# Loading the states and wo on ScalarE's queue, subtracting wk's low part on VectorE, and warming TensorE from zeros made on chip

## Chip, cores and metric

One Trainium2 chip, all 8 cores. Each core takes one batch row of x and runs the same program; there is no traffic between the cores. The time is that of the slowest core, in microseconds (us) of the device.

## What is computed

For each batch row (1024 tokens of 128 features), with xn the layer-normalised x, the output is x + attention(xn) + ffn(xn). The attention is a chunked fast-weight recurrence over 16 heads; the ffn is a mixture of 8 experts with a top-p router.

```python
q = silu(x @ Wq.T); k = silu(x @ Wk.T); v = x @ Wv.T         # 16 heads of 64
lr = sigmoid(x @ Wlr.T) * BASE_LR; wd = sigmoid(x @ Wbeta.T) * BASE_WD   # means over chunks of 64 tokens
def step(W_in, W_out):                                        # one chunk, every head
    p_q = softmax(q @ W_in);  o = p_q @ W_out
    p = softmax(k @ W_in);    a = v @ W_out;   s = sum(p * a)
    W_in  = wi * W_in  - li * grad_in(k, -(p * a - p * s))
    W_out = wo * W_out - lo * grad_out(-p, v)
out = x + o @ Wo.T + sum_e gate_e * (relu(xn @ W1[e] + b1) @ W2[e] + b2)
```

## The kernel before

The program is written by hand for each engine, with semaphores between them. After a preamble it runs 66 slots (`SLOTS`); a slot handles a unit, which is one chunk of 64 tokens and one quad of 4 heads. Chunk by chunk and quad by quad, slot r does the products z (from `w_in` and q, k) and the output map (from `w_outT` and `wo_s`) of its unit, and the learning steps of the units before. The projections and the experts' products are put between.

Products that need more precision than float32r gives are made as three: each weight is split into `hi`, the part rounded to float32r, which ScalarE copies (`split_hi`, L458), and `lo`, the rest, which is a subtraction (`split_lo`: L401 on GpSimd, L912 on VectorE). The same is done with the transposed xn (`xnT_hi` L463, `xnT_lo` L912). The weights come in pieces of 128x512 (256 KB), numbered n: 0, 1, 2 are the first halves of wq, wk, wv, 3, 4, 5 the second halves, and 6 onwards the experts' w1. `VECTOR_SPLITS` says how many pieces VectorE subtracts (piece 0), and GpSimd does the rest.

**The preamble**, which the change touches:

- SyncE issues the loads (L350, L360, L367): half of x, wq, wk, wv, four pieces of the state w_in, wq's second half, four pieces of the state w_out, the second halves of wk and wv, wo, and then w1, w2 and the rest. ScalarE issues `front_s` (identity, rate and router weights, biases; 164 KB) and `row_s` (selectors; 72 KB).
- VectorE normalises in links (`layernorm(0, n)`, n from 0 to 8). Links 0 to 3 make mean and variance (L881 to L892). Behind link 3 it does `split_lo(0)`. GpSimd guesses 1/sqrt in `guess_rstd` (L395), links 4 to 7 (L895 to L901) do a Newton step on the guess, and link 8 writes xn, four tiles of 128x128 (L907). `xn_ready` counts two halves.
- ScalarE does `split_hi(0..2)`, the two `xnT_hi`, scales w_in (L538), then two tanh (L503), two copies of xnT (L470), `split_hi(3)`, a third tanh and `split_hi(4)`.
- GpSimd does `split_lo(1)` to `split_lo(4)` as soon as their hi parts are there.
- TensorE waits for `front_s`, does `WARM_UP` = 4 products of 328 columns on the identity, transposes xn in two parts (L621), and projects q and k of the first three pairs of heads (`project_qk`, bank b_proj or b_up). Then slot 0 begins with the products into b_zm.

A float32 product shows in the trace as two matmul instructions, so the 4 of the warm-up are 8.

What slot 0 waits for on TensorE:

```python
eng.wait_ge(qk_ready, step * PAIRS + 2 * k + 2)
if r < QUADS:
    eng.wait_ge(w_in_set, 1)
    eng.wait_ge(w_out_load, 16 * 4)
    eng.wait_ge(wo_load, 16)
```

Of the kernel before, what the change touches and what calls it, by code (L numbers as in the profile page):

```python
# [11 lines left out]
P = 128  # L12
# [7 lines left out]
def build(nc, x, wqT, wkT, wvT, w1, w2, b2, front_pack, row_pack, state_pack, woT, out):  # L20
# [3 lines left out]
    PAIRS = HD // P  # L24
# [20 lines left out]
    with ctx:  # L45
# [103 lines left out]
        front_load = sem("front_load")  # L149
        row_load = sem("row_load")  # L150
        split_load = [sem(f"split_load{n}") for n in range(6 + E)]
        w_in_load = sem("w_in_load")
        w_out_load = sem("w_out_load")
        wo_load = sem("wo_load")
        out_load = sem("out_load")
        consts_set = sem("consts_set")
        zeros_set = sem("zeros_set")
        w_in_set = sem("w_in_set")
# [70 lines left out]
                 for w, parts in ((wqT, wq_s), (wkT, wk_s), (wvT, wv_s))]  # L229
        SPLIT += [(w1[e], [t[:, e] for t in w1_s]) for e in range(E)]  # L230
        QKV_SPLITS = 6
        VECTOR_SPLITS = 1


        W_IN_SCALE, QK_SCALE = 0.5, 2.0


        WARM_UP = 4
        FIRST_PAIRS = 3
        FFN_SLOT = 3  # L240
        PROJ_SLOT = 3
# [98 lines left out]
        @block.sync  # L340
        def _(eng):
            def load_x(g):
                eng.dma_start(res[:, g * GT:(g + 1) * GT],
                              x[g * GTOK:(g + 1) * GTOK].rearrange("(t p) d -> p t d", p=P)).then_inc(x_load[g], 16)

            def load_weights(n):

                if n >= LANDED + RING:
                    eng.wait_ge(lo_rest_ready, n - RING - VECTOR_SPLITS + 1)
                eng.dma_start(raw(n), SPLIT[n][0]).then_inc(split_load[n], 16)  # L350

            load_x(0)
            for n in range(3):
                load_weights(n)
            def load_state(i, loaded):

                for s, rows in halves():
                    for h in range(2):
                        slots, pairs = slice(h, PAIRS, 2), slice(s ^ h, PAIRS, 2)
                        eng.dma_start(states[rows, i, slots], state_pack[rows, i, pairs]).then_inc(loaded, 16)  # L360

            load_state(0, w_in_load)
            load_weights(3)
            load_state(1, w_out_load)
            for n in (4, 5):
                load_weights(n)
            eng.dma_start(wo_s[:], woT).then_inc(wo_load, 16)  # L367
            for n in range(6, LANDED + RING):
                load_weights(n)
            eng.wait_ge(zeros_set, 1)  # L370
            for dst, src in ((w2_s[:], w2.rearrange("e (t f) d -> f e t d", f=P)), (b2_s[0:E], b2)):
                eng.dma_start(dst, src).then_inc(out_load, 16)
            load_x(1)
            for n in range(LANDED + RING, len(SPLIT)):
                load_weights(n)


            for tile in range(TILES):
                step, t = divmod(tile, 2)
                eng.wait_ge(y_used, (step + 1) * 2 * E - 1 + t)  # L380
                eng.wait_ge(attn_added, tile + 1)
                eng.dma_start(out[tile * P:(tile + 1) * P], res[:, tile]).then_inc(out_stored, 16)
            eng.wait_ge(out_stored, 16 * TILES)

        @block.gpsimd
        def _(eng):
            eng.memset(minus_half[:], -0.5).then_inc(consts_set, 1)
            eng.memset(b2_s[:], 0.0).then_inc(zeros_set, 1)
            eng.memset(gateT[:], 0.0).then_inc(zeros_set, 1)
            eng.wait_ge(consts_set, 1)  # L390

            def guess_rstd(g):

                eng.wait_ge(ln_chain, g * LN_LINKS + 4)
                eng.tensor_tensor(rstd[:], var_eps[:], minus_half[:], ALU.pow).then_inc(rstd_guess, 1)  # L395

            def split_lo(n):

                _, parts = SPLIT[n]
                eng.wait_ge(hi_ready, n + 1)  # L400
                eng.tensor_tensor(parts[1], raw(n), parts[0].bitcast(F32), ALU.subtract)\  # L401
                    .then_inc(lo_rest_ready, 1)

            def gates(g, n):

                eng.wait_ge(gate_chain, g * GATE_LINKS + n)
                if n == 6:

                    op = eng.tensor_tensor(eq[:].rearrange("p t i j -> p t (i j)"), eq[:].rearrange("p t i j -> p t (i j)"),
                                           tri_s.unsqueeze(1).broadcast_to([P, GT, E * E]), ALU.mult)  # L410
                if n == 7:
                    op = eng.tensor_tensor(gt[:], gt[:], eq[:], ALU.add)
                if n == 8:
                    op = eng.tensor_tensor(eq[:], gt[:], prob[:].unsqueeze(2).broadcast_to([P, GT, E, E]), ALU.mult)
                op.then_inc(gate_chain, 1)

            guess_rstd(0)
            for n in range(VECTOR_SPLITS, QKV_SPLITS - 1):
                split_lo(n)

            for slot in range(SLOTS):
                if learns(r := slot - 1):

                    step, c, k, _, _ = unit_of(r)
                    bs = slice(2 * k, 2 * k + 2)
                    if c == 0 and k == 0 and step % 2 == 0:
                        eng.wait_ge(rates_ready, step // 2 + 1)
                    eng.wait_ge(a_mm, r + 1)
                    eng.tensor_tensor(states[:, 0:2, bs], states[:, 0:2, bs],  # L429
                                      wd_s[:, :, bs, step * SC + c].unsqueeze(3).broadcast_to([P, 2, 2, CHUNK]),  # L430
                                      ALU.mult).then_inc(decayed, 1)
                if live(r := slot):

                    eng.wait_ge(erec_ready, r + 1)

                    if r >= 2 * QUADS:
                        eng.wait_ge(attn_mm, attended(r))
                    eng.tensor_tensor(pz[:, r // QUADS % 2, r % QUADS], ez[:, r % 2], erec[:, r % 2].unsqueeze(2).broadcast_to([P, 4, CHUNK]),  # L438
                                      ALU.mult).then_inc(p_ready, 1)
                if slot in POOL_GATES_SLOT:  # L440
                    for n in POOL_GATE_LINKS:
                        gates(POOL_GATES_SLOT.index(slot), n)
                if slot == 0:
                    split_lo(QKV_SPLITS - 1)
                if 1 <= slot <= E:
                    split_lo(QKV_SPLITS + slot - 1)
                if slot == GUESS_SLOT:
                    guess_rstd(1)

        @block.scalar  # L450
        def _(eng):
            eng.dma_start(front_s[:], front_pack).then_inc(front_load, 16)
            eng.dma_start(row_s[:], row_pack).then_inc(row_load, 16)

            def split_hi(n):
# [78 lines left out]
                split_hi(n)  # L534
            hi_xnT(0)
            hi_xnT(1)
            eng.wait_ge(w_in_load, 16 * 4)
            eng.activation(w_in, w_in, ACT.Copy, scale=W_IN_SCALE).then_inc(w_in_set, 1)  # L538
            for pair in range(FIRST_PAIRS - 1):
                tanh_qk(0, pair)  # L540
# [65 lines left out]
        def _(eng):  # L606
# [50 lines left out]
            def project_qk(step, pair):  # L657
                n = step * PAIRS + pair
                c = slice(pair * P, (pair + 1) * P)
                tok = slice(step * TOK, (step + 1) * TOK)  # L660
                if pair == 0:
                    eng.wait_ge(xnT_ready, min(step, 2) + 1)
                if step == 0 and pair == 0:
                    eng.wait_ge(lo_first_ready, VECTOR_SPLITS)
                    eng.wait_ge(lo_rest_ready, 2 - VECTOR_SPLITS)
                if step == 0 and pair == PAIRS // 2:
                    eng.wait_ge(lo_rest_ready, 5 - VECTOR_SPLITS)

                if step == 0 and pair >= 2:
                    eng.wait_ge(qk_ready, n - 1)  # L670
                if step:
                    eng.wait_ge(qk_ready, n)
                    if n > PAIRS:
                        eng.wait_ge(vT_ready, n - PAIRS)
                o = qk_bank(step, pair)
                mm3(o[:, 0:TOK], [w[:, c] for w in wq_s], xnT_s, tok)
                mm3(o[:, TOK:2 * TOK], [w[:, c] for w in wk_s], xnT_s, tok).then_inc(qk_mm, 1)
# [75 lines left out]
                        op = mm(b_y[n, 0:D], gateT[:, tok], b2_s[:], start=False)  # L753
                op.then_inc(attn_mm, 1)

            eng.wait_ge(front_load, 16)

            for _ in range(WARM_UP):
                mm(b_zm[:, 0, 0:front_s.shape[1]], id_s, front_s[:])
            for part in range(2):  # L760
                transpose_xn(part)
            for pair in range(FIRST_PAIRS):
                project_qk(0, pair)
# [1 line left out]
            for slot in range(SLOTS):  # L765
                if live(r := slot):
# [2 lines left out]
                    eng.wait_ge(qk_ready, step * PAIRS + 2 * k + 2)  # L769
                    if r < QUADS:  # L770
                        eng.wait_ge(w_in_set, 1)
                        eng.wait_ge(w_out_load, 16 * 4)
                        eng.wait_ge(wo_load, 16)
                    else:
                        eng.wait_ge(state_ready, r - QUADS + 1)
# [95 lines left out]
        def _(eng):  # L871
# [152 lines left out]
            for n in range(LN_LINKS + 1):  # L1024
                layernorm(0, n)
                if n == 3:
                    split_lo(0)
            for part in range(2):
                split_xnT(part)
            for pair in range(FIRST_PAIRS - 1):  # L1030
# [122 lines left out]
```

## Time and profile before

| | us |
|---|---|
| median of 3 runs | 280.21 (280.07 to 281.07) |
| the profiled execution | 279.6 |
| its span on the slowest core (core 5) | 277.7 |
| spans of the 8 cores | 274.6 to 277.7 |
| TensorE busy | 261.0 (94%) |
| ScalarE busy | 198.8 (72%) |
| VectorE busy | 181.3 (65%) |
| GpSimd busy | 100.6 (36%) |

The span runs from the first to the last instruction of a core; 1.9 us of the profiled execution lie around it. TensorE is the engine that is nearly always busy. In the page's picture by slices of 6.9 us its digits are 4, 7, 5, 9, 6 and then 8 and 9 only, so what is not steady work lies in the first 35 us.

### The profile page before, as it was taken

How to read it: one execution, taken by the hardware profiler on the slowest of the kernel's cores; microseconds unless marked ns; L12 is line 12 of the kernel's file. 1: busy time of each engine (PE TensorE's matmuls, PEld its weight loads, DVE VectorE, ACT ScalarE, POOL GpSimd, SP SyncE). 2: the span in 40 equal slices, each digit the busy share in tenths (PEclk: the TensorE clock that was granted, in tenths of full speed). 3: DMA queues.
4: the chain of work that ended last, by engine and by line, in shares of the span. 5: the costliest groups of instructions: out<-in, count | busy, mean ns of one | idle time of the engine just before them, and what ended most of it. 6: DMA issues, size and time to landing. Idle time of an engine off the chain costs nothing.

```text
span 277.7 us, 11108 instructions; the slowest of 8 cores (274.6 to 277.7 us)
## 1 busy us (share of the span) xinstructions
PE 261.0 (94%) x4168; PEld 237.6 (86%) x4168; DVE 181.3 (65%) x786; ACT 198.8 (72%) x862; POOL 100.6 (36%) x152
## 2 busy tenths in 40 slices
PE   4759688999999999999999999999999999999996
PEld 3438587899999989999989989999999999999995
DVE  3714778758867868666678657677767677667422
ACT  2745888878877788667877767677767777777761
POOL 3432559554422323232254223223333234224210
PEclk9968999999999999999999999999999999999999
DMA  6998002200000000000000000000000000000000
GB/s 179 230 283 251 3 2 78 78 2 5 4 2 2 4 4 19 2 6 4 0 5 1 2 4 13 10 4 2 4 2 4 2 2 22 5 2 2 4 2 19
DMA packets 7876, 8.82 MB, mean 32 GB/s; under 512 B 2632, under 2 KB 4880, under 8 KB 7824
## 3 DMA queue, kind: packets, MB, share of 16 engines
q1 hardware_dynamic: 7600, 7.87, 10.5%
q8 instruction: 34, 0.56, 0.8%
q10 hardware_dynamic: 224, 0.24, 0.3%
q14 instruction: 18, 0.15, 0.2%
HBM read 7.59 MB, written 0.52 MB: 29 GB/s over the span
## 4 chain that ended last, share of the span: by engine, by line
PE 87%; ACT 3%; SPq 3%; DMA 3%; DVE 2%; issue 1%; DVEq 0%
PE b_exp L608 21%; PE b_up L608 15%; PE b_zm L608 14%; PE b_proj L608 11%; PE b_y L608 8%; PE b_ag L608 7%; PE b_ag L824 5%; DMA wo_s<-in_woT 3%; PE b_ag L828 2%; PE b_ag L825 2%; SPq L360 2%; ACT ez L530 2%; SPq L350 1%; DVE nmax L1037 0%; DVE qkT L989 0%
## 5 line engine op out<-in xcount | busy, mean ns | idle before, releaser
L530 ACT ACTIVATE ez<-b_zm,nmax 128x64 f32<-128x64 f32 x256 | 78.7, 319 | 50.6 <-DVE nmax L1037 50.5
L438 POOL TENSOR_TENSOR pz<-ez,erec 128x256 f32<-128x256 f32 x64 | 39.6, 618 | 125.7 <-DVE erec L1082 125.6
L608 PE MATMUL b_exp<-w_s,hbuf 128*128 128x128 f32 x504 | 66.9, 275 | 0.2 <-issue 0.2
L608 PEld LDWEIGHTS b_exp<-w_s,hbuf 128*128 128x128 f32 x504 | 61.6, 191 | 0.8 <-issue 0.6
L1037 DVE TENSOR_REDUCE nmax<-b_zm 128x4 f32<-128x256 f32 x64 | 27.1, 424 | 43.7 <-PE b_zm L608 43.5
L530 ACT ACTIVATION_READ_ACCUMULATOR ez<-b_zm,nmax 128x1 f32 x256 | 53.6, 209 | 0.0
L524 ACT ACTIVATE hbuf<-b_up,front_s 128x256 f32<-128x256 f32 x112 | 48.9, 513 | 0.7 <-PE b_up L608 0.7
L429 POOL TENSOR_TENSOR states<-states,rates 128x256 f32<-128x256 f32 x60 | 37.5, 625 | 27.2 <-PE b_ag L608 25.2
L1052 DVE TENSOR_TENSOR kv<-b_ag,rates 128x256 f32<-128x256 f32 x60 | 25.4, 424 | 17.9 <-PE b_ag L825 15.6
L608 PE MATMUL b_zm<-wo_s,states 64*64 64x128 f32 x512 | 29.0, 296 | 7.4 <-DMA wo_s<-in_woT 3.6
L608 PE MATMUL b_up<-xnT_hi,w_hi 128*128 128x256 f32 x112 | 32.5, 290 | 0.0
L608 PE MATMUL b_up<-xnT_hi,w_lo 128*128 128x256 f32 x112 | 31.5, 281 | 0.0
L608 PE MATMUL b_up<-xnT_lo,w_hi 128*128 128x256 f32 x112 | 31.3, 280 | 0.0
L1059 DVE CUSTOM_DVE_ANT_0 pa_tok<-b_ag,p_tok 128x64 f32<-128x64 f32 x120 | 22.1, 222 | 11.6 <-ACT p_tok L561 11.5
L1076 DVE SCALAR_TENSOR_TENSOR g_tok<-b_ag,s_tok,p_tok 128x64 f32<-128x64 f32 x120 | 28.2, 276 | 0.0
L608 PEld LDWEIGHTS b_zm<-wo_s,states 64*64 64x64 f32 x512 | 13.7, 132 | 15.4 <-issue 4.7
L608 PE MATMUL b_zm<-qkT,states 64*64 64x128 f32 x512 | 26.1, 271 | 0.0
L569 ACT ACTIVATE out_map<-b_zm 128x256 f32<-128x256 f32 x64 | 25.9, 405 | 0.0
L1071 DVE TENSOR_TENSOR states<-states,b_ag 128x256 f32<-128x256 f32 x60 | 25.0, 416 | 0.0
L561 ACT ACTIVATE p_tok<-b_ag 128x128 f32<-128x128 f32 x60 | 16.7, 278 | 10.9 <-PE b_ag L828 10.9
L1004 DVE SCALAR_TENSOR_TENSOR res<-b_exp,gate,res 128x128 f32<-128x128 f32 x63 | 21.6, 342 | 3.0 <-PE b_exp L608 2.9
L989 DVE SCALAR_TENSOR_TENSOR qkT<-tanh_s,b_proj 128x512 f32<-128x512 f32 x28 | 19.2, 685 | 4.7 <-ACT tanh_s L503 4.7
(152 smaller groups left out, 611.6 us busy)
## 6 DMA issues: line engine op xcount, KB each, us to landing
raw_ring<-in_w SPq DMA_DIRECT2D x6, 256.0 KB, 2.7
res<-in_x SPq DMA_DIRECT2D x2, 256.0 KB, 4.3
qkT<-in_wqT SPq DMA_DIRECT2D x2, 256.0 KB, 5.1
qkT<-in_wkT SPq DMA_DIRECT2D x2, 256.0 KB, 5.4
qkT<-in_wvT SPq DMA_DIRECT2D x2, 256.0 KB, 6.2
states<-in_state_pack SPq DMA_DIRECT2D x8, 64.0 KB, 5.0
wo_s<-in_woT SPq DMA_DIRECT2D x1, 512.0 KB, 7.2
qkT<-in_w SPq DMA_DIRECT2D x2, 256.0 KB, 8.3
```

The lines of the kernel that those rows point to most:

```text
L429: eng.tensor_tensor(states[:, 0:2, bs], states[:, 0:2, bs], wd_s[:, :, bs, step * SC + c].unsqueeze(3).broadcast_to([P, 2, 2, CHUNK]), ALU ...
L438: eng.tensor_tensor(pz[:, r // QUADS % 2, r % QUADS], ez[:, r % 2], erec[:, r % 2].unsqueeze(2).broadcast_to([P, 4, CHUNK]), ALU.mult).the ...
L524: op = eng.activation(hbuf[:, e % 2, ft], up_bank(i)[:, n * TOK:(n + 1) * TOK], ACT.Relu, bias=b1_s[:, e * FT + ft:e * FT + ft + 1])
L530: return eng.activation(ez[:, r % 2, n], z_ps[:, n % 2, n // 2], ACT.Exp, bias=nmax[:, r % 2, n:n + 1], accum_out=esum[:, r % 2, n:n + 1])
L569: eng.activation(out_map[:, odd, 2 * k:2 * k + 2], map_ps, ACT.Copy).then_inc(map_ready, 1)
L608: return eng.matmul(o, a, b, start=start, stop=stop, **kw)
L1004: eng.scalar_tensor_tensor(res[:, tile], y_bank(i)[:, 0:D], gate[:, tile, e:e + 1], res[:, tile], ALU.mult, ALU.add).then_inc(y_used, 1)
L1037: eng.tensor_reduce(nmax[:, r % 2].rearrange("p (a b) -> p b a", b=2), z_ps, AX.X, ALU.max, negate=True)\
L1052: eng.tensor_tensor(kv[:, r % 2].rearrange("p a s d -> p (a s) d"), kv_ps.rearrange("p (a d) -> p a d", d=CHUNK), lr_s[:, k, :, step * SC ...
L1059: op = eng.tensor_tensor_reduce(out=pa_tok[:, h], in0=a_ps[:, h], in1=p_tok[:, r % 2, h], scale=1.0, scalar=0.0, op0=ALU.mult, op1=ALU.add ...
L1071: eng.tensor_tensor(blocks, blocks, grad_ps.rearrange("p h i d -> p i h d"), ALU.add).then_inc(state_ready, 1)
L1076: op = eng.scalar_tensor_tensor(g_tok[:, r % 2, h], a_ps[:, h], s_tok[:, r % 2, h:h + 1], p_tok[:, r % 2, h], ALU.subtract, ALU.mult)
```

## The change

The states come in three DMAs instead of eight, and ScalarE's queue issues them and wo, between `front_s` and `row_s`. The upper 64 partitions come as one contiguous piece of 256 KB; the lower 64, whose pairs of heads are swapped, come as two of 128 KB. SyncE issues only x and the weights. VectorE subtracts pieces 0 and 1 (wq and wk) behind link 3, and GpSimd's subtractions begin with piece 2 and wait until xn is written. TensorE's warm-up no longer waits for `front_s`: it multiplies zeros that GpSimd writes into a buffer (`ez`), 13 products of 256 columns ahead of the first transposes and one ahead of the second.

```diff
-        VECTOR_SPLITS = 1
+        VECTOR_SPLITS = 2
-        WARM_UP = 4
+        WARM_UP = 13, 1
 # SyncE
             load_x(0)
-            for n in range(3):
+            for n in range(QKV_SPLITS):
                 load_weights(n)
-            def load_state(i, loaded):
-                for s, rows in halves():
-                    for h in range(2):
-                        slots, pairs = slice(h, PAIRS, 2), slice(s ^ h, PAIRS, 2)
-                        eng.dma_start(states[rows, i, slots], state_pack[rows, i, pairs]).then_inc(loaded, 16)
-            load_state(0, w_in_load)
-            load_weights(3)
-            load_state(1, w_out_load)
-            for n in (4, 5):
-                load_weights(n)
-            eng.dma_start(wo_s[:], woT).then_inc(wo_load, 16)
 # GpSimd
+            eng.memset(ez[:, 0], 0.0).then_inc(warm_set, 1)
             eng.memset(minus_half[:], -0.5).then_inc(consts_set, 1)
...
             guess_rstd(0)
+            eng.wait_ge(xn_ready, 2)
             for n in range(VECTOR_SPLITS, QKV_SPLITS - 1):
                 split_lo(n)
 # ScalarE
             eng.dma_start(front_s[:], front_pack).then_inc(front_load, 16)
+            upper, lower = half_of(0), half_of(1)
+            eng.dma_start(states[upper], state_pack[upper]).then_inc(state_load, 16)
+            for h in range(2):
+                eng.dma_start(states[lower, :, h:PAIRS:2], state_pack[lower, :, 1 - h:PAIRS:2]).then_inc(state_load, 16)
+            eng.dma_start(wo_s[:], woT).then_inc(wo_load, 16)
             eng.dma_start(row_s[:], row_pack).then_inc(row_load, 16)
...
-            eng.wait_ge(w_in_load, 16 * 4)
+            eng.wait_ge(state_load, 16 * 3)
             eng.activation(w_in, w_in, ACT.Copy, scale=W_IN_SCALE).then_inc(w_in_set, 1)
 # TensorE
                     eng.wait_ge(lo_first_ready, VECTOR_SPLITS)
-                    eng.wait_ge(lo_rest_ready, 2 - VECTOR_SPLITS)
...
-            eng.wait_ge(front_load, 16)
-            for _ in range(WARM_UP):
-                mm(b_zm[:, 0, 0:front_s.shape[1]], id_s, front_s[:])
-            for part in range(2):
+            warm = ez[:, 0].rearrange("p a n -> p (a n)")
+            eng.wait_ge(warm_set, 1)
+            for part, count in enumerate(WARM_UP):
+                for _ in range(count):
+                    mm(b_zm[:, 0, 0:2 * P], warm[:, 0:P], warm)
+                if part == 0:
+                    eng.wait_ge(front_load, 16)
                 transpose_xn(part)
...
                         eng.wait_ge(w_in_set, 1)
-                        eng.wait_ge(w_out_load, 16 * 4)
                         eng.wait_ge(wo_load, 16)
 # VectorE
             for n in range(LN_LINKS + 1):
                 layernorm(0, n)
                 if n == 3:
-                    split_lo(0)
+                    for i in range(VECTOR_SPLITS):
+                        split_lo(i)
```

## Rows read from the trace of the kernel before

**Rows 1.** Spans and mean granted clock of four of the eight cores.
```profile
core 0: 275.5 us, clock 0.993
core 1: 277.1 us, clock 0.988
...
core 3: 274.6 us, clock 0.994
...
core 5: 277.7 us, clock 0.988
```

**Rows 2.** Timeline of TensorE, core 1 and core 0: start, us, what, idle before.
```profile
19.34 0.45 PE L608 MATMUL b_zm<-wo_s,states 64*64 64x128 f32 x8
...
17.66 0.45 PE L608 MATMUL b_zm<-wo_s,states 64*64 64x128 f32 x8
```

**Rows 3.** Timeline of TensorE, core 5.
```profile
13.35 0.28 PE L608 MATMUL b_proj<-xnT_hi,wk_lo 128*128 128x256 f32 x1
...
17.21 0.71 PE L608 MATMUL b_zm<-wo_s,states 64*64 64x128 f32 x8 [3.58 <-DMA wo_s<-in_woT]
```

**Rows 4.** Windows, core 5: busy time by engine, granted clock, DMA share, GB/s.
```profile
5.00:10.00 5.00, 4.23 (x10) 2.01 (x8) 4.27 (x17) 2.17 (x4) 2.50 (x3) 1.00 1.03 231
...
17.00:19.00 2.00, 1.79 (x19) 1.49 (x20) 0.60 (x2) 0.14 (x1) 0.00 (x0) 0.50 1.05 291
```

**Rows 5.** Timeline of GpSimd, core 1.
```profile
9.83 1.28 POOL L401 TENSOR_TENSOR wk_lo<-qkT,wk_hi 128x512 fp32r<-128x512 f32 x1
```

**Rows 6.** Timeline of VectorE, core 1: two links of the normalisation and xn.
```profile
10.01 1.12 DVE L897 TENSOR_TENSOR newton<-newton,var_eps 128x4 f32<-128x4 f32 x1
11.17 1.19 DVE L899 TENSOR_SCALAR newton<-newton 128x4 f32<-128x4 f32 x1
...
12.59 1.12 DVE L907 TENSOR_SCALAR xn<-res,mean,rstd 128x128 f32<-128x128 f32 x4
```

**Rows 7.** Timeline of ScalarE and VectorE, core 5.
```profile
5.66 0.63 ACT L458 ACTIVATE wq_hi<-qkT 128x512 fp32r<-128x512 f32 x1 [2.59 <-DMA qkT<-in_wqT]
...
6.32 0.69 DVE L912 TENSOR_TENSOR wq_lo<-qkT,wq_hi 128x512 fp32r<-128x512 f32 x1 [0.48 <-ACT wq_hi L458]
...
7.06 0.16 DVE L895 TENSOR_TENSOR newton<-rstd 128x4 f32<-128x4 f32 x1
...
7.82 0.63 ACT L458 ACTIVATE wk_hi<-qkT 128x512 fp32r<-128x512 f32 x1 [1.53 <-DMA qkT<-in_wkT]
7.85 2.06 DVE L907 TENSOR_SCALAR xn<-res,mean,rstd 128x128 f32<-128x128 f32 x4
```

**Rows 8.** Chain of work that ended last, core 5: start, us, what.
```profile
9.85 7.22 DMA wo_s<-in_woT
```

**Rows 9.** Timeline of SyncE's queue, core 5.
```profile
2.70 2.81 SPq L360 DMA_DIRECT2D states<-in_state_pack  x4
```

**Rows 10.** Timeline of ScalarE, core 1.
```profile
9.12 0.63 ACT L458 ACTIVATE wk_hi<-qkT 128x512 fp32r<-128x512 f32 x1 [0.95 <-DMA qkT<-in_wkT]
```

**Rows 11.** DMA queues, core 5: packets, MB, share; 2.6 to 3.4 us, then 4.7 to 5.5.
```profile
q1 hardware_dynamic: 273, 0.14, 59.8%
q10 hardware_dynamic: 101, 0.11, 41.4%
...
q1 hardware_dynamic: 74, 0.12, 61.8%
q10 hardware_dynamic: 64, 0.06, 31.0%
```

**Rows 12.** Timeline of GpSimd, core 5.
```profile
0.77 0.20 POOL L388 MEMSET b_s<- 128x128 f32 x1
```

**Rows 13.** Timeline of TensorE, core 0: warm-up and transposes.
```profile
4.23 4.74 PE L608 MATMUL b_zm<-front_s 128*128 128x328 f32 x8 [4.23 <-DMA front_s<-in_front_pack]
12.15 0.46 PE L621 MATMUL b_y<-front_s,xn 128*128 128x128 f32 x2 [3.18 <-DVE xn L907]
12.66 0.69 PE L621 MATMUL b_ag<-front_s,xn 128*128 128x128 f32 x2
```

**Rows 14.** Timeline of VectorE, core 0: xn.
```profile
11.49 1.11 DVE L907 TENSOR_SCALAR xn<-res,mean,rstd 128x128 f32<-128x128 f32 x4
```

More of the change, by code:

```diff
@@ L151, in build @@
         split_load = [sem(f"split_load{n}") for n in range(6 + E)]
-        w_in_load = sem("w_in_load")
-        w_out_load = sem("w_out_load")
+        state_load = sem("state_load")
         wo_load = sem("wo_load")
         out_load = sem("out_load")
+        warm_set = sem("warm_set")
         consts_set = sem("consts_set")
```

## The prediction, made before the change was run

> **What bounds the kernel now.** I read the spans of the cores first. They lie 3.1 us apart, from 274.6 to 277.7 us, and the slowest core makes the time [rows 1]. Since every core computes the same on its own row, the timelines of TensorE show where they part: at the first product of slot 0 (b_zm from wo_s and states; "z" below). On core 1 it starts at 19.34, on core 0 at 17.66 [rows 2]. Take the start from the span: 277.1 - 19.34 = 257.8, 275.5 - 17.66 = 257.8. Behind z the cores run alike, and a microsecond at z is a microsecond of the span. So the steady part is left alone, and the whole forecast is about when z starts and at which clock.
>
> Core 5, the slowest, breaks the rule: z at 17.21, and 277.7 - 17.21 = 260.5, so 2.7 us more are lost behind it. Its row says that z waited 3.58 us for wo_s, though the last product ahead of it had begun at 13.35 [rows 3], and the granted clock from 17 us on is 0.50: after the wait the engine ran at 1.2 GHz, half of its 2.4 [rows 4]. Written as a core at full clock its z stands at 17.21 + 2.7 = 19.9. Only a core that is early enough meets the wait: core 1, 0.6 us less in span, has none in its row [rows 2].
>
> What holds core 1 is seen on GpSimd and VectorE. GpSimd subtracts wk_lo from 9.83 on, 1.28 us long, and wv_lo at once behind it [rows 5]. In that stretch two links of VectorE's normalisation, each over 128x4, take 1.12 and 1.19 us [rows 6]; the same links are 0.16 on core 5, where GpSimd is idle then [rows 7]. That is 2.0 us in the chain from x to z. Core 5 pays a little later: its four xn took 2.06 against 1.12 on core 1, beside GpSimd's wk_lo [rows 6, 7].
>
> **The change part by part.**
>
> *wo and states on ScalarE's queue.* wo was issued last of what slot 0 needs, at 9.85, and landed 7.2 us later [rows 8]. Issued from ScalarE it leaves near 3.6, behind four issues of at most 0.70 us (SyncE took 2.81 for four of the states' issues [rows 9]). Ahead of it on its queue are 164 KB of front_s and 512 KB of states, so 1.2 MB have to pass until wo is in. If this queue gets a third to a half of 231 GB/s [rows 4], that takes 10 to 15 us: landed between 12 and 17. The earliest z below is about 17, so I put the wait at 0 (bounds 0 and 1 us). This removes core 5's 2.7 us of lost clock and its wait, but the maximum only falls to the next core, core 1: at most 277.7 - 277.1 = 0.6 us from this part alone.
>
> *Four more issues on ScalarE.* Four at 0.70 put its table load and all behind it 2.8 us later. The first activation, wq_hi, had 2.59 us of idle ahead of it on core 5, waiting for its transfer [rows 7], and core 1's wk_hi still had 0.95 [rows 10]. Cost 0 on core 1, and 0.2 on core 5, in wq_lo, which does not lead the chain (wk does, next). The scaling of w_in waits on ScalarE for the states, and the first tanh is queued behind it, for which silu and z wait. It needs them near 13.5 on core 1; 676 KB are through by then even at a third of 231 GB/s (8.8 us). Cost 0; 1 us if the small pieces of the lower half hold them up.
>
> *wk_lo moved to VectorE, inside the normalisation.* The newton links now stand behind wk_lo, and this behind wk_hi, and this behind the landing of wk. This wait is new. From the start of wk_hi: 0.63 for it and 0.03 to hand over (core 5: 5.66 to 6.32), 0.74 for a low part until the next link (6.32 to 7.06), 0.79 for four links without GpSimd beside them (7.06 to 7.85) [rows 7]. So xn starts 2.19 behind wk_hi. Core 1: 9.12 + 2.19 = 11.31 where it was 12.59, a gain of 1.28. Core 5: 7.82 + 2.19 = 10.01 where it was 7.85, a loss of 2.16, which its 3.58 of idle and its lost clock cover.
>
> *GpSimd held back.* It makes the links and xn clean (counted above). wv_lo now starts behind xn, at about 13.5, and ends 1.3 later [rows 5]; its reader is the v product, over 2 us behind z. The later low parts already waited for ScalarE. Cost 0; if the cover went, 1.3.
>
> *How late wk lands now.* Before, ScalarE's queue (q10) had 72 KB of row_s behind front_s, and then nothing; now it has the states. Between x and wk SyncE's queue (q1) moves 512 KB (wq, wk). In two stretches in which both had work the shares of the DMA engines were 59.8 to 41.4 and 61.8 to 31.0 [rows 11]. At 41 to 60 the states take 350 KB next to those 512, less the 72 of before: 278 KB at 231 GB/s, 1.2 us. At one half to one half, 512 - 72 = 440 KB, 1.9 us. At 31 to 62, 256 - 72 = 184 KB, 0.8 us. Nothing at all is the lower bound. I take 1.2, from the stretch where both queues had most to do. x itself shared the engines with front_s before and does so now: 0, and if x came 1 us later, wk would still be the later one; the guess of rstd ended ahead of the link at 10.01 [rows 6], and 1 us later is still ahead of the new start of the links, 11.7.
>
> The Trainium skill's page "DMA: Bandwidth & Descriptors", section "Queues, rings and completion order", says that each DMA engine serves the queues in turn, a whole packet of some descriptors from one before it switches. By that rule one state DMA of 256 KB would stand ahead of wk, less the 72 KB of row_s, an estimate of 0.8 us and 278.2 in all. The traces agree with turns of some kind, since neither queue ever had nothing in these two stretches; the length of a turn they do not show.
>
> *Warm-up from zeros.* It starts once GpSimd has set 256 columns, twice the 0.20 us of 128 [rows 12], so near 1.1, where core 0 started at 4.23 with front_s. Thirteen products of 256 columns are 26 instructions, as 4 were 8. The 8 of 328 columns took 4.74 us [rows 13], 0.59 each, so 0.46 for 256: 12 us at 1.2 GHz and 6 at 2.4. Core 0's first two transposes took 0.46 and the next two 0.69 [rows 13]: the clock had risen during or just behind the warm-up, and fell again after 3.18 us of idle. With a rise 3 to 6 us after the start the new warm-up ends between 8 and 10. xn's first half is ready at 11.3 + 1.2 + 0.6 = 13.1 on core 1, so it delays nothing there, even if the clock never rose. But it leaves 3 to 5 us of idle ahead of the transposes, in which the clock may fall as it did on core 0. From the start of xn to z core 1 took 19.34 - 12.59 = 6.75 and core 0 took 17.66 - 11.49 = 6.17 [rows 2, 6, 14]. With the clock up, by core 5: from xn at 7.85 to the last product ahead of z, begun at 13.35 [rows 3, 7] and 0.28 long, 5.8, less the 0.9 of its stretched xn of which about half lay in this chain: 5.3. I take core 0's 6.17: a warmed engine and then some three us of idle is the nearest history.
>
> **The sum** for core 1: wk_hi at 9.12 + 1.2 = 10.3, xn at 10.3 + 2.19 = 12.5, z at 12.5 + 6.17 = 18.7, span 18.7 + 257.8 = 276.5. Core 5, whose wk_hi began at 7.82 [rows 7], stays 1.3 below by the same sum. Against 277.7 that is -1.2 us. The profiled execution took 279.6, so 278.4 by its own measure. The median of the runs, 280.21, is 0.6 higher; the losses of core 5's kind, which the change takes away, are the likeliest to make it so, so I don't carry all of it: 278.6.
>
> **Rivals.**
>
> A, the forecast, 0.42: wk 0.8 to 1.9 us later, clock partly lost. Its own range is 277.7 to 279.3.
>
> B, the clock stays up from the warm-up to z, 0.20: 5.3 instead of 6.17, 0.9 us less: 277.7. For it: the start at 1.1 gives more busy time than any core had. Against it: the idle time behind it.
>
> C, the two queues do not hinder each other, wk lands as before, 0.10: 1.2 us less: 277.4; with B's clock 276.5. For it: 231 GB/s, while 17 to 19 us showed 291, so the engines had room. Against it: their share was 1.03 in the same stretch [rows 4].
>
> P, exactly one piece of the states (the 256 KB upper half) passes between wq and wk, 0.08: 256 - 72 = 184 KB at 231 GB/s, 0.8 us instead of 1.2: 278.2. For it: the 2 to 1 stretch [rows 11]. The Trainium skill's page on DMA, cited above, would have it so.
>
> D, the gain is eaten, 0.11: wk 1.9 late and all at 1.2 GHz: xn at 13.2, z at 13.2 + 6.75 = 20.0, span 277.8, the same as before: 279.7 to 280.2.
>
> E, slower, 0.09: ScalarE's queue gets through first. Its 1,024 KB of states and wo less 72 KB stand ahead of wk: 952 KB at 231 GB/s are 4.1 us, xn on core 1 at 15.4, z at 22.2, span 280.0, time 281.9 to 282.5. It decides from the point where wk is 3.3 us later (9.12 + 3.3 + 2.19 + 6.75 = 21.4, 1.4 us above 19.9).
>
> **How the numbers follow.** Half a per cent, 1.4 us, is what a measurement of this kernel tells from no change: below 278.8 is faster, above 281.6 slower. Faster takes 0.21 of A, 0.18 of B, 0.09 of C and 0.06 of P: 0.54. Slower is E and 0.01 for an x that lands later than I allow: 0.10. The rest is 0.36. The range leaves out E above (0.09) and the corner of B and C together below, and takes in D: 276.9 to 280.4.
>
> **What would show it.** On every core of the changed kernel: no wait for wo at z; z plus 257.8 gives the span; VectorE's links at 0.16 to 0.2 each, four xn in 1.1; newton starts 0.7 behind the end of wk_hi, with VectorE idle ahead of wk_lo. The wait of wk_hi for its transfer, beside 9.12 and 7.82, gives the lateness: 1.2 is right, under 0.5 is C, over 3 is E. The granted clock and the length of the two transposes tell A from B. I am wrong if x lands over 1 us later, if wo or the states are what z or tanh waits for, or if the first warm-up ends behind xn.

## The result, and the profile after

The changed kernel takes 278.20 us (median of 4 runs, 278.10 to 278.77), and the kernel before, on the same chip, 280.14 (279.94 to 281.07). The ratio is 0.9928, with a 95% interval of 0.9902 to 0.9954: 0.7% faster, clear of noise. The profiled execution took 278.22 us around a span of 276.4 on its slowest core, and the cores span 274.3 to 276.4 where they spanned 274.6 to 277.7.

Spans and mean granted clock of the cores of the changed kernel, the same four as in [rows 1] and core 6:

```profile
core 0: 275.2 us, clock 0.994
core 1: 274.3 us, clock 0.994
...
core 3: 274.7 us, clock 0.994
...
core 5: 276.4 us, clock 0.994
core 6: 276.0 us, clock 0.994
```

Core 1, which the forecast followed, is now the fastest of the eight, and core 5 is the slowest again, for another reason. In the four runs the slowest core was 5, 1, 3 and 7: which core is late is decided anew in each execution.

The start of z (TensorE's timeline; core 5, core 1, core 6), to lay beside [rows 2] and [rows 3]:

```profile
18.49 0.45 PE L603 MATMUL b_zm<-wo_s,states 64*64 64x128 f32 x8
...
16.41 0.45 PE L603 MATMUL b_zm<-wo_s,states 64*64 64x128 f32 x8
...
16.74 0.70 PE L603 MATMUL b_zm<-wo_s,states 64*64 64x128 f32 x8
```

Nobody waits for wo. The span less the start is 257.9 for cores 5 and 1, as before, and 259.3 for core 6, whose eight took 0.70 instead of 0.45: it ran at 1.2 GHz there (granted clock 0.50 from 17 to 20 us).

VectorE, core 5, beside [rows 6] and [rows 7]:

```profile
10.46 0.69 DVE L907 TENSOR_TENSOR wk_lo<-qkT,wk_hi 128x512 fp32r<-128x512 f32 x1 [1.26 <-ACT wk_hi L453]
11.07 0.15 DVE L890 TENSOR_TENSOR newton<-rstd 128x4 f32<-128x4 f32 x1
...
11.86 1.11 DVE L902 TENSOR_SCALAR xn<-res,mean,rstd 128x128 f32<-128x128 f32 x4
```

The new wait is there (VectorE stands idle for 1.26 us until wk_hi is done), and the links and xn are clean on every core: four xn take 1.11 to 1.12 where they took 1.11 to 3.09.

ScalarE, core 5, and then the chain of work that ended last on this core, from its third issue to the first silu. The scaling of w_in now waits for the states:

```profile
9.80 0.63 ACT L453 ACTIVATE wk_hi<-qkT 128x512 fp32r<-128x512 f32 x1 [1.32 <-DMA qkT<-in_wkT]
...
15.69 0.63 ACT L533 ACTIVATE states<-states 128x512 f32<-128x512 f32 x1 [1.60 <-DMA states<-in_state_pack]
16.23 0.58 ACT L498 ACTIVATE tanh_s<-b_proj 128x512 f32<-128x512 f32 x1
```
```profile
2.42 13.25 DMA states<-in_state_pack
15.67 0.02 issue
15.69 0.63 ACT states L533
16.32 0.49 ACT tanh_s L498
16.82 0.02 issue
16.84 0.70 DVE qkT L984
```

In [rows 8] the chain's long piece was the DMA of wo; now it is that of the states, 13.25 us. All eight cores show this wait, 0.25 to 1.65 us long. The DMA queues show what passed in the meantime (core 5; packets, MB and share from 8.5 to 9.5, from 11 to 12 and from 4 to 6 us, then issues of ScalarE with their size and the time from issue to landing):

```profile
q1 hardware_dynamic: 96, 0.17, 73.0%
q10 hardware_dynamic: 322, 0.08, 42.7%
...
q1 hardware_dynamic: 162, 0.29, 90.2%
q10 hardware_dynamic: 161, 0.04, 19.1%
...
q1 hardware_dynamic: 194, 0.26, 99.5%
q10 hardware_dynamic: 4, 0.01, 1.5%
...
wo_s<-in_woT ACTq DMA_DIRECT2D x1, 512.0 KB, 14.6
...
states<-in_state_pack ACTq DMA_DIRECT2D x1, 256.0 KB, 7.4
...
states<-in_state_pack ACTq DMA_DIRECT2D x1, 128.0 KB, 13.3
```

The upper half of the states, 256 KB in large pieces, was in at 1.21 + 7.4 = 8.6. The lower half, as many bytes in 1,024 pieces of 256 bytes, took until 15.7. From 8.5 to 9.5, 322 packets of ScalarE's queue (q10) moved 0.08 MB while 96 of SyncE's (q1) moved 0.17. From 11 to 12 the two queues moved equally many packets, 161 and 162, and a seventh of the bytes, 0.04 against 0.29 MB. Earlier, from 4 to 6, q10 moved 4 packets in all on this core, while q1 moved 194. Nothing in these rows says what held q10 there.

### The profile page after: what moved, and what is told of

Read it like the earlier page. It is cut to its first block, busy times and chain, and to the rows that moved or that the text cites. A ratio compares the mean times of both kernels' runs of the same rounds, so it can differ in the third digit from the quotient of the medians.

```text
span 276.4 us, 11142 instructions; the slowest of 8 cores (274.3 to 276.4 us)
## 1 busy us (share of the span) xinstructions
PE 263.9 (95%) x4188; PEld 241.9 (88%) x4188; DVE 180.9 (65%) x787; ACT 198.9 (72%) x862; POOL 99.6 (36%) x152
## 3 DMA queue, kind: packets, MB, share of 16 engines
q1 hardware_dynamic: 5280, 6.82, 8.9%
## 4 chain that ended last, share of the span: by engine, by line
PE 87%; DMA 5%; ACT 4%; DVE 2%; issue 1%; ACTq 1%; DVEq 0%
PE b_exp L603 21%; PE b_up L603 15%; PE b_zm L603 14%; PE b_proj L603 12%; PE b_y L603 8%; PE b_ag L603 7%; PE b_ag L819 5%; DMA states<-in_state_pack 5%; PE b_ag L823 2%; PE b_ag L820 2%; ACT ez L525 2%; DVE qkT L984 1%; DVE nmax L1033 0%; ACT tanh_s L498 0%; PE b_exp L649 0%
## 5 line engine op out<-in xcount | busy, mean ns | idle before, releaser
L603 PEld LDWEIGHTS b_zm<-wo_s,states 64*64 64x64 f32 x512 | 13.6, 131 | 11.8 <-DVE qkT L984 3.4
## 6 DMA issues: line engine op xcount, KB each, us to landing
wo_s<-in_woT ACTq DMA_DIRECT2D x1, 512.0 KB, 14.6
```

The costliest lines, as they stand in the source:

```text
L603: return eng.matmul(o, a, b, start=start, stop=stop, **kw)
```

## The experiments

Each kernel was timed in five rounds against the kernel before, on one chip for each of three groups. The chips differ by more than the effects (medians of the kernel before: 281.74, 282.46 and 280.64 us), so ratios are to the kernel before of the same group, and microseconds are compared within a group only. The table has means over the eight cores of the one profiled execution of each kernel: start of wk_hi, start of xn, from xn to z, z, and the span less z; then the ratio with its interval.

| kernel | wk_hi | xn | xn to z | z | span - z | ratio |
|---|---|---|---|---|---|---|
| before | 7.92 | 10.59 | 7.52 | 18.11 | 258.2 | 1 |
| changed | 8.80 | 10.86 | 6.51 | 17.38 | 258.0 | 0.9928 |
| **group 1** | | | | | | |
| only_compute | 8.88 | 10.95 | 7.73 | 18.68 | 258.8 | 0.9973 (0.9944 to 1.0001) |
| only_loads | 9.79 | 9.91 | 9.08 | 18.98 | 259.0 | 0.9984 (0.9956 to 1.0013) |
| only_warm | 8.49 | 10.95 | 7.60 | 18.55 | 258.4 | 0.9998 (0.9969 to 1.0028) |
| scale_late | 9.52 | 11.58 | 6.48 | 18.06 | 258.1 | 0.9941 (0.9914 to 0.9968) |
| **group 2** | | | | | | |
| whole_again | 10.39 | 12.46 | 6.63 | 19.09 | 257.8 | 0.9920 (0.9889 to 0.9951) |
| warm20 | 9.58 | 11.64 | 6.86 | 18.50 | 258.3 | 0.9933 (0.9902 to 0.9964) |
| warm20_late | 9.25 | 11.31 | 6.64 | 17.95 | 258.0 | 0.9912 (0.9873 to 0.9952) |
| states_sync_late20 | 10.90 | 12.96 | 5.75 | 18.71 | 257.9 | 0.9938 (0.9912 to 0.9965) |
| **group 3** | | | | | | |
| no_hold | 8.57 | 10.63 | 7.42 | 18.05 | 258.0 | 0.9964 (0.9935 to 0.9993) |
| no_new_warm | 9.90 | 11.96 | 7.13 | 19.09 | 258.3 | 0.9995 (0.9969 to 1.0021) |
| sync_all | 8.78 | 10.85 | 6.17 | 17.02 | 257.7 | 0.9894 (0.9861 to 0.9928) |
| sync_all20 | 8.92 | 10.98 | 5.98 | 16.96 | 257.8 | 0.9872 (0.9842 to 0.9901) |

Two things are the same everywhere: the span is z plus 257.5 to 258.3 on every core whose products ran at the full clock behind z (about 0.28 us each instead of 0.41), and where VectorE subtracts wk_lo, xn starts 2.06 behind wk_hi (2.14 on one core). On 23 of the 112 profiled cores they ran slower behind z, and there it is 258.8 to 260.6.

**One part alone.**

```diff
 # only_compute: before, and
-        VECTOR_SPLITS = 1
+        VECTOR_SPLITS = 2
             guess_rstd(0)
+            eng.wait_ge(xn_ready, 2)
```

> The kernel before with one part of the change: VectorE subtracts wk_lo behind link 3, GpSimd waits until xn is written. Loads and warm-up as before. Theory 1 (the gain is GpSimd out of VectorE's links, and the maximum falls with it): links at 0.16 to 0.2 us, xn starts 2.1 behind wk_hi on every core, wk_hi where it was (mean 7.9), z up to 1.3 us earlier on the cores with late wk, but early cores now still meet the wait for wo near 17.1 and its lost clock: 0.5 to 1.0 us faster than before, 279.2 to 279.7. Rival (the gain comes from the loads): within 0.3 us of before.

Measured: 281.20 us against 281.74, ratio 0.9973. The links are clean, and the cores run straight into the wait for wo. Core 4: xn, then z, then the window behind it:

```profile
9.47 1.12 DVE L907 TENSOR_SCALAR xn<-res,mean,rstd 128x128 f32<-128x128 f32 x4
```
```profile
18.32 0.71 PE L609 MATMUL b_zm<-wo_s,states 64*64 64x128 f32 x8 [2.54 <-DMA wo_s<-in_woT]
```
```profile
19.00:21.00 2.00, 2.00 (x18) 1.45 (x11) 1.02 (x2) 1.02 (x7) 0.00 (x0) 0.50 1.00 342
```

Its xn starts early, it waits 2.54 us for wo, and the clock is at 0.50 behind that. Four cores waited over 2 us, and the span less z reached 260.6 on core 4. What the part gives ahead of z is lost at z. wk_hi was expected at 7.9 in the mean, as before, and started at 8.88 with the loads of before: the landing of wk moves by as much from one execution to the next as the change was said to move it.

The median is 0.5 us lower than before, between the theory (0.5 to 1.0) and the rival (under 0.3), and the interval reaches 1: the time decides neither.

```diff
 # only_loads: before, and
-            load_state(0, w_in_load)   # and load_state(1, ...), wo_s on SyncE
+            eng.dma_start(states[upper], state_pack[upper])...   # ScalarE, then two for lower, then wo_s
```

> The kernel before with one part of the change: states in three DMAs and wo on ScalarE's queue. Theory 1: wk lands 0.9 us later, as in the changed kernel, which GpSimd's wk_lo hands on; GpSimd still beside the links; no wait for wo, but the states land at 13 to 15 us and hold ScalarE's scaling of w_in: 0 to 0.6 us faster. Rival (the loads carry the gain): 1.2 to 2 us faster. Second rival (alone they cost, since wk and the states are both late): 0.5 us slower.

Measured: 281.38 against 281.74, ratio 0.9984. Core 0, GpSimd and ScalarE:

```profile
10.79 1.27 POOL L387 TENSOR_TENSOR wk_lo<-qkT,wk_hi 128x512 fp32r<-128x512 f32 x1 [3.27 <-ACT wk_hi L449]
```
```profile
15.62 0.63 ACT L529 ACTIVATE states<-states 128x512 f32<-128x512 f32 x1 [3.00 <-DMA states<-in_state_pack]
```

wk is late here too. On five cores the links and xn now miss GpSimd because its wk_lo comes behind them (xn starts at 9.91 in the mean). But ScalarE does wk_hi and wv_hi ahead of xnT_hi, so the first projection waits for that: on these five cores it stood idle for 1.2 to 2.0 us until xnT_lo was done. The scaling of w_in waits for the states, by 2.54 us in the mean, and the first tanh is behind it. No core waits for wo, but five lost their clock behind z (span less z 259.3 to 260.1). The gain and the losses cancel.

```diff
 # only_warm: before, and
-        WARM_UP = 4
+        WARM_UP = 13, 1
+            eng.memset(ez[:, 0], 0.0).then_inc(warm_set, 1)
```

> The kernel before with one part of the change: the warm-up of 13 and 1 products on zeros. Theory 1: the engine idles 2 to 4 us behind it, as before, and the clock falls at about the same place: within 0.3 us of before. Rival (the warm-up carries the gain through the clock): z 0.5 to 1 us behind xn sooner than 6.2 to 6.7, 0.7 us faster or more.

Measured: 281.52 against 281.74, ratio 0.9998. No gain by itself: the idle time behind it (1.9 to 4.1 us, with xn at 8.9 to 12.3) and the waits for wo (three cores, 1.2 to 2.1 us) remain.

The three add up to 0.45% where the whole gives 0.7 to 0.8%. The intervals are too wide to call this difference shown. A mechanism for it is in the traces: each part alone runs into a wait that another part takes away.

**The late states.**

```diff
 # scale_late: the changed kernel, and
-            eng.wait_ge(state_load, 16 * 3)
-            eng.activation(w_in, w_in, ACT.Copy, scale=W_IN_SCALE).then_inc(w_in_set, 1)
             for pair in range(FIRST_PAIRS - 1):
                 tanh_qk(0, pair)
+            eng.wait_ge(state_load, 16 * 3)
+            eng.activation(w_in, w_in, ACT.Copy, scale=W_IN_SCALE).then_inc(w_in_set, 1)
```

> The changed kernel with ScalarE's scaling of w_in, which waits for the states, moved behind the first two tanh. Theory 1 (the late states are what follows xn on seven cores): the first tanh starts as soon as its projection is done, z 0.5 to 0.9 us earlier on these cores, 277.3 to 277.8 where the changed kernel had 278.2. Rival (the projections at 1.2 GHz set z, the wait for the states was beside them): the same as the changed kernel within 0.2 us, or 0.2 slower, since the scaling's 0.6 us now stand ahead of z.

Measured: ratio 0.9941, against 0.9928 and 0.9920 for the whole on two other chips: no gain. From xn to z it took 6.48, against 6.51 and 6.63. This is what the rival said: at 1.2 GHz two pairs of projections end about when the states arrive, and the scaling's 0.6 us stand ahead of z instead. Two cores kept their clock until z, and waited for wo there: core 0 by 1.08 us and core 2 by 0.52, with 6.54 and 5.96 from xn to z. Less the wait that is 5.4 to 5.5, so the late scaling is worth something where the clock is up.

```diff
 # warm20: the changed kernel, and      # warm20_late: also the edit of scale_late
-        WARM_UP = 13, 1
+        WARM_UP = 20, 1
```

> The changed kernel as it is, for the comparison on the same chip as its variants. All theories: 0.5 to 0.9% below the kernel before, no wait for wo, the states awaited by ScalarE on most cores, z 6.3 to 6.7 behind xn.

> The changed kernel with 20 products in the first warm-up instead of 13, so that TensorE is busy until about the time xn is there. Theory 1 (the late states hold ScalarE anyway): the 18 projections run at 2.4 GHz, but the first tanh still waits for the states and z moves by less than 0.3 us on most cores; the engine then idles in that wait and may lose its clock behind z, as core 6 of the changed kernel did: within 0.4 us of the changed kernel. Rival (the clock sets z): z 5.3 to 5.7 behind xn and 0.9 us faster.

> The changed kernel with both: 20 products and the scaling of w_in behind the first two tanh. Theory 1 (clock and states each hide the other): z 5.3 to 5.8 behind xn where the states have landed by then, 0.7 to 1.2 us faster than the changed kernel. Rival (wk and the states land too late for either to matter): the same within 0.3 us, with a wait for wo or for the scaled w_in at z.

Measured: whole_again 279.91 (ratio 0.9920), warm20 280.19 (0.9933), warm20_late 279.47 (0.9912). The longer warm-up alone gives nothing, since the scaling, and with it the first tanh, waits for the states (1.39 us in the mean), and three cores lost their clock behind z (258.9, 258.9 and 259.6). Both together give 0.4 us in the medians, less than the interval. The third limit, wo, shows up then on six of eight cores; core 5 of warm20_late:

```profile
18.63 0.45 PE L603 MATMUL b_zm<-wo_s,states 64*64 64x128 f32 x8 [1.47 <-DMA wo_s<-in_woT]
```

Clock, states and wo stand within about a microsecond of each other, and taking one away uncovers the next. Where they hardly stood in the way the price of B is nearly met: core 0 of warm20_late took 5.58 from xn to z, 0.16 of it a wait for wo.

**Which queue.**

```diff
 # states_sync_late20: warm20_late, with the three state DMAs on SyncE behind wv; wo stays on ScalarE
 # sync_all: the changed kernel, with the three state DMAs and wo on SyncE:
             load_x(0)
-            for n in range(QKV_SPLITS):
+            for n in range(3):
                 load_weights(n)
+            eng.dma_start(states[upper], state_pack[upper])...   # and two for lower, then wo_s
+            for n in range(3, QKV_SPLITS):
+                load_weights(n)
 # sync_all20: sync_all with WARM_UP = 20, 1
```

> As the one before, and the three state DMAs go back to SyncE's queue behind wv; only front, wo and row are on ScalarE's. Theory 1 (the states on ScalarE's queue make wk 0.9 us later and wait themselves for their turns): wk_hi 0.5 to 1 us earlier, the states in by 12, wo as a competitor of wk instead of them; 0.5 to 1 us faster than the kernel with both. Rival (any 512 KB on ScalarE's queue delay wk as much, now it is wo): wk_hi as in the changed kernel, no gain over the one before.

Measured: 280.20, ratio 0.9938, 0.7 us above warm20_late in the medians, inside the intervals. There is no gain, as the rival said. wk_hi came no earlier (10.90 in the mean, against 9.25 and 10.39); from the landing of x to wk_hi it took 5.97 in the mean, and 3.7 to 4.9 in the kernels with the states on ScalarE's queue. So wo's 512 KB beside wq and wk delay wk at least as much as the states do. They also land early: core 2's wo, and then its z, which waited for nothing:

```profile
wo_s<-in_woT ACTq DMA_DIRECT2D x1, 512.0 KB, 8.2
...
18.77 0.45 PE L604 MATMUL b_zm<-wo_s,states 64*64 64x128 f32 x8
```

This run bears on why the states were late. The 164 KB of front_s and the 512 KB of wo were through ScalarE's queue at 1.22 + 8.2 = 9.4; in the changed kernel front_s and the 512 KB of the states, as many bytes on the same queue, took until 15.7 on core 5. What differs on that queue is the size of the pieces. SyncE's queue begins alike, with x, wq, wk and wv, but has the states behind them here. On five of eight cores, whose clock stayed up, xn to z took 5.33 to 5.37; the three that lost it took 6.34 to 6.43.

> The changed kernel with the three state DMAs and wo back on SyncE's queue, right behind wv and ahead of the second halves of the weights; ScalarE issues front and row only. Theory 1 (whatever stands on ScalarE's queue next to wq and wk makes wk later; only the order counts): wk_hi 1 to 2 us earlier than in the changed kernel on the same chip, the states in by 12, so no wait of ScalarE for them, wo in by 14, z 1 to 1.5 us earlier, 0.3 to 0.5% faster than the changed kernel. Rival (wk's landing is not set by the other queue, and the later wk of the changed kernel is chance): wk_hi as in the changed kernel, and the same time.

Measured: 277.94 against 280.64, ratio 0.9894. No core waits for the states or for wo. Core 3, ScalarE, and the landings of SyncE's issues from 2 to 6 us:

```profile
7.47 0.63 ACT L454 ACTIVATE wk_hi<-qkT 128x512 fp32r<-128x512 f32 x1 [1.02 <-DMA qkT<-in_wkT]
11.66 0.62 ACT L534 ACTIVATE states<-states 128x512 f32<-128x512 f32 x1
```
```profile
wo_s<-in_woT SPq DMA_DIRECT2D x1, 512.0 KB, 8.0
...
states<-in_state_pack SPq DMA_DIRECT2D x1, 256.0 KB, 7.0
states<-in_state_pack SPq DMA_DIRECT2D x2, 128.0 KB, 7.3
```

The two small DMAs need 7.3 us on this core where the last of them on core 5 of the changed kernel needed 13.3, and wo 8.0 where it needed 14.6. These are a fast core here and the slowest there; over all cores it is 6.9 to 9.3 against 9.7 to 12.0 (median of the two), and 7.7 to 10.6 against 12.6 to 14.6. wk_hi starts at 8.78 in the mean, where the changed kernel had 8.80 and no_hold, on this chip, 8.57: that it comes 1 to 2 us earlier was expected and is not shown.

This run also prices the clock inside one execution. TensorE stood idle ahead of its first transpose for 0.90 and 1.62 us on cores 2 and 3 and for 2.10 to 4.04 on the other six. The windows from 12 to 14 us, core 3 and core 4:

```profile
12.00:14.00 2.00, 1.27 (x13) 1.07 (x11) 0.97 (x3) 1.58 (x4) 0.00 (x0) 1.00 1.13 376
...
12.00:14.00 2.00, 2.00 (x10) 1.71 (x9) 0.85 (x2) 0.92 (x3) 0.90 (x1) 0.50 1.10 381
```

Cores 2 and 3, at 1.00, took 5.37 and 5.36 from xn to z, and the six others, with a stretch at 0.50, 6.22 to 6.82. Within the group no kernel is the changed one itself; the nearest, no_hold, has 279.54.

> As sync_all, with 20 products in the first warm-up. Theory 1 (with neither the states nor wo late, the clock is what is left): z 5.3 to 5.5 behind xn on most cores, as five cores of the kernel with the states on SyncE's queue and 20 products showed, 0.5 to 0.9 us faster than sync_all, 2.5 to 3.5 us below the kernel before. Rival (the longer warm-up now outlasts xn): the transposes start behind the warm-up and the gain is gone.

Measured: 277.24, ratio 0.9872 (0.9842 to 0.9901): the fastest version of all, 1.3% below the kernel before, with its six runs within 0.4 us. The step from sync_all is 0.7 us in the medians and inside the intervals. warm20 is the same kernel but for the queue and the order of states and wo, and had 0.9933 (0.9902 to 0.9964) on another chip. Core 1, TensorE and the window behind z:

```profile
1.10 10.67 PE L604 MATMUL b_zm<-ez 128*128 128x256 f32 x40 [1.10 <-POOL ez L381]
...
17.19 0.45 PE L604 MATMUL b_zm<-wo_s,states 64*64 64x128 f32 x8
```
```profile
15.00:18.00 3.00, 2.27 (x28) 1.77 (x28) 1.44 (x3) 2.89 (x7) 0.66 (x1) 1.00 1.05 381
```

Four cores took 5.33 to 5.37 from xn to z. The other four took 6.2 to 7.1 although the clock stayed up: their xn was there at 9.84 to 11.14, and the 40 instructions of the warm-up, 11.4 to 11.9 us long on these cores and 10.4 to 10.7 on the others, were still running. So the rival is half right, and 20 is a little long for these cores. In this execution it cost no time, since core 1 ended as late as the latest of them (275.2).

**The hold and the warm-up inside the whole.**

```diff
 # no_hold: the changed kernel, and
             guess_rstd(0)
-            eng.wait_ge(xn_ready, 2)
 # no_new_warm: the changed kernel with the warm-up of before
```

> The changed kernel without GpSimd's wait for xn. Theory 1 (GpSimd beside VectorE's links costs about 1 us for each of its low parts that meets them): wv_lo now starts when wv_hi is done, which in the changed kernel was 0.3 us ahead of xn to 0.3 us behind its start; on most cores one op of the links or of xn is stretched by 1 us, z 0 to 1 us later, 0.2 to 0.8 us slower than the changed kernel. Rival (wv lands too late to meet them any more): no difference.

Measured: 279.54 against 280.64, ratio 0.9964. Core 0, VectorE and GpSimd:

```profile
10.57 2.07 DVE L901 TENSOR_SCALAR xn<-res,mean,rstd 128x128 f32<-128x128 f32 x4
```
```profile
11.00 1.30 POOL L389 TENSOR_TENSOR wv_lo<-qkT,wv_hi 128x512 fp32r<-128x512 f32 x1 [2.40 <-ACT wv_hi L452]
```

wv_lo meets xn on all eight cores: four xn take 1.99 to 2.18 instead of 1.11. The hold is worth 0.96 us there; how much of it reaches the time was not measured on one chip with the changed kernel.

> The changed kernel with the old warm-up: 4 products on the identity, behind front_s. Theory 1 (two parts of the change need each other, and the warm-up is neither): the same as the changed kernel within 0.4 us, about 0.6% below the kernel before. Rival (the clock bought from the zeros is part of the gain): 0.5 to 1 us slower than the changed kernel, with more cores that lose clock behind z.

Measured: 280.63 against 280.64, ratio 0.9995, and 1.1 us slower than no_hold on the same chip. The rival is right, and my theory that the warm-up brings nothing is wrong: 0.9995 (0.9969 to 1.0021) lies clear of the 0.9928 and 0.9920 of the whole. Core 5, TensorE:

```profile
4.64 4.74 PE L600 MATMUL b_zm<-front_s 128*128 128x328 f32 x8 [4.64 <-DMA front_s<-in_front_pack]
...
20.19 0.63 PE L600 MATMUL b_zm<-wo_s,states 64*64 64x128 f32 x8
```

From xn to z the old warm-up takes 7.13 in the mean where the new one took 6.51 and 6.63, and three cores lost their clock behind z (258.8 to 259.4). Over all runs, 54% of the cores had a mean granted clock of 0.988 or less with the old warm-up in this kernel, 38% with the new one (whole_again), 1% with 20 products and a late scaling. The 54% is too low a count, because the clock column can read 1.00 on a core that runs at half speed. Core 6, a product and the window around it:

```profile
18.51 0.41 PE L600 MATMUL b_proj<-xnT_hi,wq_lo 128*128 128x256 f32 x1
...
17.00:19.00 2.00, 1.16 (x6) 1.09 (x6) 1.29 (x2) 1.78 (x5) 0.14 (x1) 1.00 1.04 335
```

The same product takes 0.28 at full clock. wk landed late in this one profiled execution (wk_hi 9.90 against 8.57), so the 1.1 us is not all the clock's.

## Why the prediction was right, and where it was not

**z decides, 257.8 behind it.** Shown, in 13 kernels, on every core whose products ran at full clock behind z.

**The wait for wo goes.** Right, but not for the reason given. wo was forecast to land between 12 and 17, and landed at 3.45 + 14.6 = 18.0 on core 5, half a microsecond ahead of a z at 18.49, and at 3.09 + 13.2 = 16.3 on core 1, 0.1 ahead of its z. The 1.2 MB passed at less than the third of 231 GB/s that was the lower bound. The cover was thin: warm20_late and scale_late met the wait again.

**Four more issues on ScalarE, cost 0.** Right for the issues: the table load began at 5.20 instead of 1.79 on core 5, and wq_hi still waited 1.36 us for its transfer. The cost of the states in the same paragraph failed. I had them through by 8.8 us after the start, by bytes, "cost 0; 1 us if the small pieces of the lower half hold them up". They arrived at 13.6 to 15.7, and held the scaling by up to 1.65 us: the term was put at 0 and the case was beyond its bound. Bytes were the wrong measure. The same 676 KB with wo in place of the states passed by 9.4 us (states_sync_late20). That scale_late did not gain shows how little of this wait was on the path by itself, beside projections at 1.2 GHz.

**wk_lo inside the normalisation.** Right: 2.06 from wk_hi to xn against 2.19. The gain of 1.28 on core 1 and the loss of 2.16 on core 5 cannot be read off, since wk landed at another time on each.

**GpSimd held back, cost 0.** Right: wv_lo began at 12.0 and 13.1 on cores 0 and 5, 1.3 us long, and was first read at 20.4 and 21.3.

**wk 1.2 us later.** In one pair of profiled executions it was 0.88 (7.92 to 8.80). Over all profiled executions wk_hi starts at 9.48 in the mean in the eight kernels with states and wo on ScalarE's queue and at 8.60 in the five with both on SyncE's: 0.9. (states_sync_late20, with one on each, is in neither group.) Three of the eight ran on the chip of group 2, where none of the five did; without them it is 9.32, and 0.7. Counted from the landing of x, which scatters too, wk_hi came 4.35 us behind it in the eight and 3.30 in the five, 1.05, and in each of the eight kernels but no_hold (3.70) later than in each of the five (at most 3.90). So the direction is right, and the size lies between the 0.8 of rival P and the 1.2 of A, too near to either to decide. The Trainium skill's page "DMA: Bandwidth & Descriptors" states turns of a packet in "Queues, rings and completion order". The equal counts of packets from 11 to 12 us agree with turns; the 4 packets against 194 from 4 to 6 do not look like them, and the length of a turn the rows do not show.

**The warm-up.** The 26 instructions took 8.87 us on core 5, ending at 10.0, and 2.63 us of idle followed, where 8 to 10 and 3 to 5 were forecast; on core 6 the idle was 1.24 and on the others 2.0 to 2.6. But the tail from xn to z was 6.51 in the mean where I took core 0's 6.17, and it was made of two terms where I had one: the clock fell between 11 and 14 on seven cores, and the late states stood beside it. Core 6 kept its clock until it waited for the states, and still took 6.62: either of the two is enough to make the tail long. Rival B, the clock up throughout, would have cost 5.3; the cores with the clock up and nothing late give 5.33 to 5.37. The sum gave the warm-up no term of its own; no_new_warm puts it at about 0.7% of the time, 1.9 us by ratios across chips and 1.1 against no_hold on one chip, part of it the later wk of that execution or of the chip.

**Core 1 as the slowest.** Wrong: it was an accident of one execution that its x and wk were late (x at 6.32, then 4.32). The sum for it came to z at 18.7; the slowest core had 18.49, made of wk_hi at 9.80 (forecast 10.3), 2.06 (2.19) and 6.63 (6.17). The errors cancel, to a span of 276.4 against 276.5. The forecast of 278.6 for a measured 278.2 owes its closeness to that, and to the second term of the tail being covered by the first.

**The extra 0.6 us between profile and median** that I half claimed: the two medians are now 280.14 and 278.20, 1.9 apart, and the two profiled executions 1.4.

Rivals D and E did not come; the change is neither eaten nor slower. What was not among the rivals is that the second queue may cost more than it gives. With 13 products this is not clear of noise: sync_all has 0.9894 (0.9861 to 0.9928) and the changed kernel 0.9928 (0.9902 to 0.9954). With 20 it is, by intervals that just fail to meet: sync_all20 0.9872 (0.9842 to 0.9901) and warm20 0.9933 (0.9902 to 0.9964), on two chips. Queue and order were moved together, so which of the two gives the 0.6% is not shown.

## What to carry to other kernels

Where cores do the same work, subtract the start of the steady part from each core's span first: a constant there tells that only the preamble is to be studied, and a core that leaves it tells of a lost clock. Do not count on a second DMA queue for more room at the start of a kernel: here it made the load that was needed first about a microsecond later, and the best version had everything on one queue in order of need. Count the pieces of a load and not only its bytes, since small ones beside large ones are late. When several limits lie within a microsecond, a change to one looks worthless until the others are moved too, so they have to be tried together.

## What was not expected of the hardware

Two queues moved equally many packets, 161 and 162 in a microsecond, and the one with pieces of 256 bytes a seventh of the bytes: 128 KB issued at 2.42 landed 13.25 us later. As part of one line on SyncE's queue such DMAs took 6.9 to 9.3. And each GpSimd subtraction over 128x512 stretched a VectorE op that it met by about a microsecond whatever the op's size: 0.16 to 1.12 and 1.19 for links of 128x4, and four xn from 1.11 to 2.07 together beside one subtraction and to 3.09 beside two.
